# Output weights in nine parts, the last head's value products after part three, and ScalarE copies in the Sinkhorn scaling

**Trace summary.** One profiled execution on the slowest core, in us unless ns is written; L12 is line 12 of the kernel. 1 busy time (PEld: TensorE's weight loads), 2 busy tenths in 40 slices (PEclk: granted clock), 3 DMA queues, 4 the chain that ended last, 5 costly groups with the idle time before them and its releaser, 6 DMA issues. The chain is left out here.

```text
span 988.4 us, 16999 instructions
## 1 busy us (share of the span) xinstructions
PE 917.9 (93%) x6065; PEld 857.0 (87%) x6065; DVE 739.9 (75%) x1463; ACT 561.3 (57%) x891; POOL 425.1 (43%) x372
## 2 busy tenths in 40 slices
PE   6999999999999999999999999999999999998500
PEld 5999999999999999999999999999999999967300
DVE  6576779766887668777686777866779767867787
ACT  2365556666676567566576566666567566564200
POOL 3574564334554434554434554434554436700000
PEclk9999999999999999999999999999999999999655
DMA  9568658565556546655556544756645766592000
GB/s 287 142 140 178 126 98 162 107 101 86 119 86 99 114 69 112 102 109 96 85 89 119 107 99 66 123 95 114 97 97 88 129 133 114 82 271 89 1 0 6
DMA packets 272708, 107.14 MB, mean 108 GB/s; under 512 B 219248, under 2 KB 264048, under 8 KB 272624
## 3 DMA queue, kind: packets, MB, share of 16 engines
q1 hardware_dynamic: 270512, 105.01, 55.0%
q10 hardware_dynamic: 2112, 1.05, 0.4%
HBM read 54.45 MB, written 0.19 MB: 55 GB/s over the span
## 5 line engine op out<-in xcount | busy, mean ns | idle before, releaser
L1033 POOL TENSOR_TENSOR rc<-rc,rs 128x512 f32<-128x512 f32 x112 | 157.0, 1402 | 377.4 <-DVE rs L1157 377.4
L535 PE MATMUL p_kv<-wv_hi,ct_hi 128*128 128x256 f32 x784 | 221.7, 283 | 1.2 <-POOL wv_lo L1015 1.2
L537 PE MATMUL p_kv<-wv_hi,ct_lo 128*128 128x256 f32 x784 | 221.7, 283 | 0.0
L536 PE MATMUL p_kv<-wv_lo,ct_hi 128*128 128x256 f32 x784 | 221.7, 283 | 0.0
L1173 DVE SCALAR_TENSOR_TENSOR planes<-scores,planes 128x896 f16<-128x896 f32 x112 | 136.9, 1223 | 77.3 <-ACT planes L846 75.6
L1189 DVE CUSTOM_DVE_ANT_0 scores<-p_s,mask_sb,n_run 128x896 f32<-128x896 f32 x112 | 128.6, 1148 | 50.9 <-PE p_s L537 49.8
L536 PE MATMUL p_kv<-ct_lo,wk_hi 128*128 128x384 f32 (+1 forms) x440 | 160.1, 364 | 0.0
L535 PE MATMUL p_kv<-ct_hi,wk_hi 128*128 128x384 f32 (+1 forms) x440 | 160.0, 364 | 0.0
L537 PE MATMUL p_kv<-ct_hi,wk_lo 128*128 128x384 f32 (+1 forms) x440 | 159.9, 363 | 0.0
L535 PEld LDWEIGHTS p_kv<-wv_hi,ct_hi 128*128 128x128 f32 x784 | 150.2, 192 | 1.5 <-issue 1.5
L537 PEld LDWEIGHTS p_kv<-wv_hi,ct_lo 128*128 128x128 f32 x784 | 150.2, 192 | 0.0
(11 more groups left out here) (191 smaller groups left out, 1706.6 us busy)
## 6 DMA issues: line engine op xcount, KB each, us to landing
ctx_raw<-in_ctxT SPq DMA_DIRECT2D x45, 256.0 KB, 6.2
stage<-in_wq SPq DMA_DIRECT2D x16, 512.0 KB, 7.0
fac_all<-fac_row SPq DMA_DIRECT2D x55, 128.0 KB, 4.1
turned<-planes SPq DMA_TRANSPOSE x224, 3.0
cos_sb<-in_cosT SPq DMA_DIRECT2D x7, 448.0 KB, 3.6
sin_sb<-in_sinT SPq DMA_DIRECT2D x7, 448.0 KB, 5.8
mask_sb<-in_mask SPq DMA_DIRECT2D x14, 224.0 KB, 3.6
stage<-in_wk SPq DMA_DIRECT2D x4, 512.0 KB, 5.7
```

Of the source, the lines that this page charges most:

```text
L535: nc.tensor.matmul(out, w_hi, x_hi, start=start, stop=False)
L536: nc.tensor.matmul(out, w_hi, x_lo, start=False, stop=False)
L537: return nc.tensor.matmul(out, w_lo, x_hi, start=False, stop=stop)
L1033: nc.gpsimd.tensor_tensor(rc[:, i // 2, f], rc[:, i // 2, f], rs[:, i // 2, f], ALU.add).then_inc(k_rotated, 1)
```

**Timings so far.**

| | us |
|---|---|
| time, median of 3 runs (lowest, highest) | 991.53 (990.53, 991.76) |
| profiled execution: its time, its span | 990.23, 988.4 |
| busy: TensorE, VectorE, ScalarE, GpSimd | 917.9, 739.9, 561.3, 425.1 |
| VectorE scans of the scaling, x98 | 21.2 |
| VectorE copies `sq<-sx`, x98 | 16.3 |
| VectorE reciprocals `sq<-sx`, x98 | 21.1 |

**Task.**

```python
x = x + attention(layernorm(x), ctx, ctx, mask, wq, wk, wv, wo)   # 32 query heads, 8 key heads, head size 128, ends in out @ wo
x = x + gelu(layernorm(x) @ ((w1.T @ w2.T) * sparse_mask) + b2)
x = x + streams(layernorm(x))

# in streams(), for each token, Z = 4x4 logits / 0.1
for _ in range(50):
    u = -logsumexp(Z + v[None, :], axis=-1)
    v = -logsumexp(Z + u[:, None], axis=-2)
H_res = exp(Z + u[:, None] + v[None, :])
```

**Patch.** The two parts of the output weights with seven rows become parts of four and three each, so there are nine parts and not seven. The loads, roundings and subtractions follow the new numbers, and their places in the order of each engine move. The last head's value products come after row 10 of the projection and not after row 17; on ScalarE that head's second `act_pt` comes ahead of the rounding of rows 18 to 24 and not behind it. In the scaling, the copies of turns 16 to 97 are issued by ScalarE, and each scan from 17 on waits for VectorE's reciprocal and for ScalarE's copy.

```diff
-        WO_FIRST = [0, 4, 7, 11, 18, 25, 29, 32]
+        WO_FIRST = [0, 4, 7, 11, 15, 18, 22, 25, 29, 32]
...
+        def scaled(n):
+
+            return 3 * n if n <= SHARED else 3 * SHARED + 2 * (n - SHARED)
+
+        def sums_to_rows(n):
+            return sx[:, n:n + NS - 1, 7].unsqueeze(1).to_broadcast([TOK, NS, NS - 1])
...
                     load_wo(2)
                     load_wo(3)
+                    load_wo(4)
...
                         sp.wait_ge(scores_ready, 16 * NB)
-                        load_wo(4)
+                        load_wo(5)
+                        load_wo(6)
...
-            project_out(0, 18)
+            project_out(0, WO_FIRST[3])
             pe_pv(pe, h, 1, 0, v_count)
             pe_pv(pe, h, 1, 1, v_count)
-            project_out(18, HQ).then_inc(pe_step, 1)
+            project_out(WO_FIRST[3], HQ).then_inc(pe_step, 1)
...
                         act_wo_hi(act, 3)
+                        act_wo_hi(act, 4)
...
             act_acc_hi(act, 2)
-            act_wo_hi(act, 4)
             act_pt(act, 8 * NB - 1, 1)
             act_wo_hi(act, 5)
             act_wo_hi(act, 6)
+            act_wo_hi(act, 7)
             act_acc_hi(act, 3)
+            act_wo_hi(act, 8)
...
+            for n in range(SHARED, 2 * SINK - 2):
+                act.wait_ge(sk_linear, scaled(n) + 1)
+                nc.scalar.activation(sq[:, :, 2:7:2], sums_to_rows(1), ACT.Copy).then_inc(sums_copied, 1)
             act.wait_ge(dve_step, DVE_FLAG)
             again = act.value_load(wide_flag[0:1, 0:1])
...
             wo_low(4)
+            wo_low(5)
             acc_add(h, HKV - 1)
             acc_normalise(3)
-            wo_low(5)
+            wo_low(6)
+            wo_low(7)
             acc_low(3)
-            wo_low(6)
+            wo_low(8)
...
             for n in range(2, 2 * SINK - 1):
-                dve.wait_ge(sk_linear, 3 * n)
+                dve.wait_ge(sk_linear, scaled(n))
+                if n > SHARED:
+                    dve.wait_ge(sums_copied, n - SHARED)
                 sink_scan(n % 2)
-                dve.wait_ge(sk_linear, 3 * n + 1)
+                dve.wait_ge(sk_linear, scaled(n) + 1)
+                if n < SHARED:
+                    sink_place()
                 if n < 2 * SINK - 2:
-                    sink_quotients()
+                    sink_invert()
```

More of the change, by code:

```diff
@@ L49 @@
 SPREAD_FLOOR = 80.0
+SHARED = 16
 assert NB * BK == KEYS and UNITS == 4
@@ L173, in perceiver @@
         wo_wk = both("wo_wk", [P, DC, 2, D], R_WK_HI)
-        wo_raw, wo_lo = ([early[:, 0:4, :], early[:, 4:7, :], wv[:, :, 1, :], ct[:, :, :], kt[:, :, :], rope[:, :, :],
+        wo_raw, wo_lo = ([early[:, 0:4, :], early[:, 4:7, :], wv[:, :, 1, :], ct[:, 0:4, :], ct[:, 4:7, :], kt[:, 0:4, :], kt[:, 4:7, :], rope[:, :, :],
                           wk[:, 0:3, 1, :]]
@@ L178, in perceiver @@
         wo_hi_wk = [place("wo_hi_wk0", [P, DC, 2, D], F32R, R_WK_HI), place("wo_hi_wk1", [P, DC, 2, D], F32R, R_WK_LO)]
+        wo_hi_ct, wo_hi_qt = (place(name, [P, 7, D], F32R, at) for name, at in (("wo_hi_ct", R_CT_LO), ("wo_hi_qt", R_QT)))
         wo_hi = [wo_hi_wv[0][:, :, 0, :], wo_hi_wv[1][:, 0:3, 0, :], wo_hi_wv[1][:, :, 1, :],
-                 place("wo_hi_ct", [P, 7, D], F32R, R_CT_LO)[:, :, :], place("wo_hi_qt", [P, 7, D], F32R, R_QT)[:, :, :],
+                 wo_hi_ct[:, 0:4, :], wo_hi_ct[:, 4:7, :], wo_hi_qt[:, 0:4, :], wo_hi_qt[:, 4:7, :],
                  wo_hi_wk[0][:, :, 0, :], wo_hi_wk[1][:, 0:3, 0, :]]
@@ L342, in perceiver @@
         kz_ready = sem("kz_ready")
+        sums_copied = sem("sums_copied")
         inv_spread = sem("inv_spread")
         acc_normal = sem("acc_normal")
+        def scaled(n):
+            return 3 * n if n <= SHARED else 3 * SHARED + 2 * (n - SHARED)
+        def sums_to_rows(n):
+            return sx[:, n:n + NS - 1, 7].unsqueeze(1).to_broadcast([TOK, NS, NS - 1])
         PE_XNT = 1
@@ L520, in _ @@
             sp.wait_ge(k_lo_ready, 16 * NB)
-            load_wo(5)
+            load_wo(7)
             sp.wait_ge(dve_step, DVE_MIXED)
-            load_wo(6)
+            load_wo(8)
             sp.wait_ge(pt_hi_ready, 2 * HKV * NB)
@@ L851, in act_wo_hi @@
                 act.wait_ge(v_projected, 16 * NB - 8)
-            elif i < 4:
+            elif i < 5:
                 act.wait_ge(v_projected, 16 * NB)
-            elif i == 4:
+            elif i < 7:
                 act.wait_ge(scores_ready, 16 * NB)
@@ L1425, in sink_scan, with sink_place, sink_invert @@
                 nc.vector.tensor_tensor_scan(flat(sx), flat(sq), flat(kz[r]), 0.0, ALU.mult, ALU.add).then_inc(sk_linear, 1)
[L1427 to L1431, removed]
+            def sink_place():
+                nc.vector.tensor_copy(sq[:, :, 2:7:2], sums_to_rows(1)).then_inc(sk_linear, 1)
+            def sink_invert():
+                nc.vector.reciprocal(sq[:, :, 1:7:2], sums_to_rows(0)).then_inc(sk_linear, 1)
             def sink_weigh(r):
@@ L1464, in _ @@
             for n in range(2, 2 * SINK - 1):
-                dve.wait_ge(sk_linear, 3 * n)
+                dve.wait_ge(sk_linear, scaled(n))
+                if n > SHARED:
+                    dve.wait_ge(sums_copied, n - SHARED)
                 sink_scan(n % 2)
-                dve.wait_ge(sk_linear, 3 * n + 1)
+                dve.wait_ge(sk_linear, scaled(n) + 1)
+                if n < SHARED:
+                    sink_place()
                 if n < 2 * SINK - 2:
-                    sink_quotients()
-            done = 6 * SINK - 5
+                    sink_invert()
+            done = scaled(2 * SINK - 2) + 1
             nc.vector.reciprocal(uu[:, :], sx[:, :, 7]).then_inc(sk_linear, 1)
```

**Effect.** The kernel needs nearly the same time, 0.15% less.

The changed kernel takes 989.73 us (median of 22 runs, 988.17 to 991.72) against 990.86 us for the kernel before (22 runs, 990.09 to 993.59). The ratio is 0.9985 with a 95% interval of 0.9979 to 0.9992, so it is faster by 0.8 to 2.1 us. The forecast was 986.5 us, 5 us less than before; measured are 1.1 us less.

What follows compares the result with a forecast made beforehand. The prediction took the output-weight projection and the scaling's single chain as the path that sets the end. Scaling about 5 us less, projection 0 us give or take 0.5: 991.5 - 5 = 986.5 us, range 984.2 to 990.4.

Steps and rivals of the forecast that it cites:

- 82 turns lose 0.083 us if ScalarE is no later than the reciprocal: Scaling, turns n = 16 to 97: copy leaves VectorE, turn falls from 0.583 to 0.50 us, 6.8 us less in all.
- ScalarE is free before turn 16: Scaling: ScalarE's last earlier work ends near 931, turn 16 comes near 933.
- a turn takes some 0.52 us, about 5 us less: Scaling: the value taken for the forecast, between turns of 0.50 us and 0.565 us.
- a turn of 0.565 us and a gain of 1.5 us: Scaling: scan with two waits, last one late, starts 0.10 us behind its source, not 0.03, in each turn.
- the turn without that cost: Scaling: a turn of 0.50 us if ScalarE's copy matches VectorE's, 6.8 us less over 82 turns.
- the value products come about 3 us sooner and the projection still ends where it did, give or take 0.5 us: Projection: products some 3 us before 896.33; last eight rows still wait for VectorE's low parts, so 0 us gained.
- The strongest way to slower: Scaling: hand-over costs 0.1 us more per turn, both sides of copy; turn 0.62 us, kernel 994.5 us; slower: chance 0.07.

**Why the prediction missed the size of the gain.**

The main cause of the outcome: moving the copy from VectorE to ScalarE is worth 0.076 us in each of 82 turns of the scaling, and waiting for it with a second semaphore took 0.063 us of that back. The turn fell only from 0.583 to 0.570 us, which is 1.1 us in all. With both instructions adding to one semaphore and the scan waiting once, the turn was 0.507 us and the kernel stood at 0.9922 of the time before, against 0.9985 for the change as made. What the second wait costs is visible in the changed kernel's trace: the instruction that waits for ScalarE's copy starts at 960.54, 0.04 us after copy and reciprocal have ended, and the scan 0.065 us behind it.

- That the scaling is one chain in which every turn counts, and that 82 turns lose 0.083 us if ScalarE is no later than the reciprocal: right in kind and nearly in size, as the kernel that waits once lost 0.076 us a turn. ScalarE's copy started in the same instant as the reciprocal and lasted as long, 0.22 us.
- That ScalarE is free before turn 16: right. Its last earlier work there ended at 932.7 in the trace after, and the scan of turn 16 started at 934.43.
- That a turn takes some 0.52 us, about 5 us less: this is the step that failed, the price of the second wait. It measured 0.570 us and 1.1 us less. The forecast had nearly the right price in hand. It had seen that a VectorE instruction with two waits started 0.10 us behind its source and not 0.03, and from that it had a turn of 0.565 us and a gain of 1.5 us; then it went, with no reason given, for a point between this and the turn without that cost, nearer to the latter. Nothing averages the two cases: the same two waits stand in each turn, so each turn pays.
- What tells the ends apart is which of the two waits is late. With one semaphore for both, and so no second wait, the cost was gone (0.507 us a turn). With the copy back on VectorE, but a wait that had long been reached written first and the late one second, it was there (0.65 us a turn, kernel 1.0061 of before). With the same two waits and the late one written first, it was nearly gone (0.586 us a turn on average, 0.9998). The trace of the kernel before already says so. The addition to `acc` at 883.52 writes its wait for TensorE first, long reached, and the one for the scaling of `acc` second, and started 0.10 us after the scaling had ended. `planes` at 826.55 writes the late wait first and a reached one second, and started 0.04 us after ScalarE had ended. The Trainium skill says in "Perfetto Trace Analysis", section "Identifying Dependency Chains", that instructions that wait on multiple engines may have EventSemaphore instructions, with the further conditions, put ahead of them. The traces here agree: such an instruction stands ahead of each scan with two waits, and when its condition is met last it costs the 0.07 us of these runs.
- That the value products come about 3 us sooner and the projection still ends where it did, give or take 0.5 us: right. They came 3.2 us sooner counted from the `l_inv` reciprocal, and the stage ended 0.31 us sooner. VectorE's weight subtractions hold the last low parts, and those came 0.27 us sooner. With the projection's new order alone, and the scaling as before, the ratio was 0.9994 (0.9985 to 1.0003).
- The strongest way to slower, a hand-over that costs 0.1 us on both sides of the copy: it did not happen. The hand-over cost what a step of VectorE's own costs, 0.03 to 0.04 us from the end of one instruction to the start of the next, on each side of the copy.

The timeline of the kernel before, in the main loop, with ScalarE's instruction and the one of VectorE that writes its late wait for it first:

```profile
825.56 0.95 ACT L846 ACTIVATE planes<-scores 128x896 f16<-128x896 f32 x1
826.55 1.19 DVE L1173 SCALAR_TENSOR_TENSOR planes<-scores,planes 128x896 f16<-128x896 f32 x1 [1.42 <-ACT planes L846]
```

**What to carry to other kernels.**

In a chain of instructions of 0.2 us, count waits as well as work. Where one wait is surely met last, write it first, so that the instruction carries it. Where both are met at about the same time, as in the changed kernel, whose copy and reciprocal ended within 0.01 us of each other, the order should not help (this was not tested); there let both producers add to one semaphore and wait once for the sum. A step moved to another engine is worth its place in the chain less what its wait costs, and here the second took five sixths of the first (0.063 of 0.076 us a turn). Where a row shows a cost under a condition (two waits, the second one late), look whether the changed code meets that condition in each turn, and put the forecast at that end rather than between the ends.

**What the runs showed of the hardware that was not expected.**

TensorE's clock fell in the middle of the projection in some executions. In the profile of the kernel with the scaling part alone TensorE stood idle for 2.1 us and then ran at its lower level for about 3.5 us. These are stretches of 5 us of that kernel, with the busy time of TensorE, weight load, VectorE, ScalarE and GpSimd, then the granted clock, the DMA share and GB/s:

```profile
890.00:895.00 5.00, 3.34 (x15) 2.44 (x13) 4.10 (x3) 5.00 (x6) 0.00 (x0) 1.00 1.18 271
895.00:900.00 5.00, 4.56 (x13) 3.63 (x14) 4.20 (x4) 5.00 (x4) 0.00 (x0) 0.66 0.70 256
```

The timeline of TensorE in the same kernel:

```profile
895.44 0.75 PE L755 MATMUL p_kv<-wo_hi_ct,acc 128*128 128x512 f32 x1 [2.11 <-DVE wo_ct_lo L1261]
895.99 0.63 PE L756 MATMUL p_kv<-wo_ct_lo,acc 128*128 128x512 f32 x1
...
898.55 0.57 PE L756 MATMUL p_kv<-wo_ct_lo,acc 128*128 128x512 f32 x1
898.96 0.40 PE L755 MATMUL p_kv<-wo_hi_ct,acc 128*128 128x512 f32 x1
```

The products started 0.43 us apart at 1.2 GHz and 0.23 us apart at 2.4 GHz, and the stage from `l_inv` to the addition of x took 28.73 us (910.84 - 882.11) where the kernel before, with the same instructions there, took 27.21 us. In the profile of the kernel with one semaphore for copy and reciprocal the clock fell in the same place, after an idle time of 2.1 us (granted clock 0.66 from 895 to 900 us), and with the projection's new order the stage took 27.38 us against 26.90 us in the changed kernel. In the other five profiles it did not fall there, after idle times of 1.6 to 2.1 us; the 2.1 us was in the kernel with the reached wait. So the length of that idle time alone does not tell when it falls; whether the new order makes the stage less sensitive to it was not tested. The times spread along with the clock: of 24 executions of the kernel before in one comparison, the 11 with a mean granted clock of 0.965 took 994.22 us and the 11 with 0.967 took 992.44 us (medians). Where the clock fell in those is not on record.

A rare irregular turn goes with the second wait: the scaling had one to two turns that were 0.07 to 0.35 us longer than their neighbours in the four kernels with two waits at the scan (0.64 after the change, 0.64 and 0.92 with the scaling part alone, 0.68 and 0.69 with the reached wait, 1.0 twice with the late wait second), and none in the three kernels with one wait. They do not come at random. With the semaphore instruction VectorE has four instructions a turn where the copy is its own, and there they are the turns after scans 34 and 66; it has three with ScalarE's copy, and there they are those after scans 83, or 41 and 83. They lie 126 to 128 VectorE instructions apart, and in each case a packet of 8 KB on the DMA queue that the profile calls "instruction" starts 0.4 to 0.9 us after the late scan. So they seem to go with the loading of the next stretch of instructions. The kernel before has such packets in the scaling too (at 945.14 and 970.21) without a longer turn; why two waits make the difference was not found.
